# A hybrid of attention and experts on eight cores: every engine's list of work in a new order, woven tile by tile across the images

## What was changed

The lists of all five engines are written out anew. Scores of the next image stand among the gram, expert and down tiles of the one before, and `combine` is turned among the first expert tiles. `USES` follows TensorE's new order; `SUMS` is the same. `shuffle` is cut into four `move_blocks` of four transfers each, all still issued by SyncE, in a new order among the loads, spreads and stores. `spread_combine` is cut into a store and four loads, and `store_result` into halves. `down` runs one group of two experts at a time. TensorE starts with nine, and before the first queries three more, matmuls of 128 columns on a constant. `load_tokens(0)` stands behind `load_image(2)`. The weights are split in three places instead of one. The arithmetic of the outputs is the same. The new code, cut, in the order SyncE, TensorE, VectorE (lines that go away are left out in most of it, as the kernel above has them):

```diff
+USES = [
+    ("groups", 0), ("fold_queries", 0), ("fold_values", 0), ("query", 0), ("value", 0), (("scores", 0), 0),
...
+    (("scores", 6), 2), (("scores", 7), 2), (("gram", 7), 0), ("query", 3), ("normed2", 0), ("cosine", 1),
+    ("router", 0), ("shared", 0), ("combine", 0), ("attended", 2), (("expert", 0, 0), 0), ("value", 3),
+    (("expert", 0, 1), 0), (("scores", 0), 3), (("expert", 0, 2), 0), (("expert", 0, 3), 0), (("expert", 1, 0), 0),
+    (("expert", 1, 1), 0), (("expert", 1, 2), 0), (("gram", 0), 1), (("expert", 1, 3), 0), (("scores", 1), 3),
+    (("gram", 1), 1), (("scores", 2), 3), (("gram", 2), 1), (("gram", 3), 1), (("scores", 3), 3), (("gram", 4), 1),
+    (("scores", 4), 3), (("gram", 5), 1), (("scores", 5), 3), (("gram", 6), 1), (("scores", 6), 3), (("gram", 7), 1),
+    (("scores", 7), 3), ("cosine", 2), ("normed2", 1), ("router", 1), ("shared", 1), ("attended", 3),
...
+            load_tokens(2)
+            move_blocks(2, 1, 1)
+            move_blocks(2, 2, 1)
+            move_blocks(2, 2, 3)
+            move_blocks(2, 2, 2)
+            move_blocks(2, 3, 1)
+            move_blocks(2, 2, 0)
+            move_blocks(2, 3, 3)
+            move_blocks(2, 3, 0)
+            move_blocks(2, 3, 2)
+            spread_store(0)
+            spread_load(0, 0, 0)
+            spread_load(0, 1, 0)
+            spread_load(0, 0, 1)
+            spread_load(0, 1, 1)
+            load_tokens(3)
+            store_result(0, 0)
+            for i in range(0, 3):
+                move_blocks(3, 0, i)
+            move_blocks(3, 1, 2)
+            move_blocks(3, 1, 3)
+            move_blocks(3, 1, 1)
+            move_blocks(3, 0, 3)
+            move_blocks(3, 1, 0)
+            move_blocks(3, 2, 3)
+            move_blocks(3, 2, 0)
+            store_result(0, 1)
+            move_blocks(3, 3, 1)
+            move_blocks(3, 2, 1)
+            move_blocks(3, 2, 2)
+            move_blocks(3, 3, 2)
+            move_blocks(3, 3, 0)
+            move_blocks(3, 3, 3)
+            spread_store(1)
+            spread_load(1, 0, 0)
+            spread_load(1, 0, 1)
+            spread_load(1, 1, 0)
+            spread_load(1, 1, 1)
+            store_result(1, 0)
+            store_result(1, 1)
...
+            def down(n, k, q):
+                if q == 0:
+                    eng.wait_ge(total_read[k], SUM_PLACE["down", n])
+                    slot, before = place(n, "shared")
+                    eng.wait_ge(slot_read[slot], before + 1)
+                    for j in range(TK):
+                        eng.matmul(total[k][:, tile(j)], shared_hidden[:, tile(k * TK + j)], shared_down[:, :],
+                                   start=(j == 0), stop=False, skip_group_check=True)
+                eng.wait_ge(hidden_done[k], Q * n + q + 1)
                 for j in range(TK):
+                    last = eng.matmul(total[k][:, tile(j)], hidden[:, q, tile(k * TK + j)], routed_down[:, q, :],
+                                      start=False, stop=(q == Q - 1 and j == TK - 1), skip_group_check=True)
+                if q == Q - 1:
+                    last.then_inc(total_filled[k], 1)
+
+            def warm_up(times):
+                eng.wait_ge(constants_set, CONSTANTS)
+                for _ in range(times):
+                    eng.matmul(total[K - 1][:, 0:P], ident[:, :], ident[:, :], start=True, stop=True)
+
...
+            warm_up(9)
             group_means(0)
             fold_queries()
             fold_values()
+            warm_up(2)
+            warm_up(1)
             queries(0)
             project_values(0)
+            for i in range(0, 3):
+                scores(0, i)
+            turn_weights(0)
+            scores(0, 3)
+            turn_weights(1)
+            attend(0, 0)
+            turn_weights(2)
             group_means(1)
+            scores(0, 4)
...
+            for i in range(0, 4):
+                attend(2, i)
             turn_normed2(0)
+            attend(2, 4)
+            turn_cosine(1, 0)
+            turn_cosine(1, 1)
+            route(0)
+            attend(2, 5)
+            shared(0)
+            attend(2, 6)
+            attend(2, 7)
+            turn_combine(0)
             turn_attended(2, 0)
+            expert(0, 0, 0)
             turn_attended(2, 1)
             project_values(3)
+            expert(0, 0, 1)
+            scores(3, 0)
+            expert(0, 0, 2)
+            expert(0, 0, 3)
+            down(0, 0, 0)
+            down(0, 0, 1)
+            for i in range(0, 3):
+                expert(0, 1, i)
+            gram(1, 0)
+            expert(0, 1, 3)
+            scores(3, 1)
+            down(0, 0, 2)
+            down(0, 0, 3)
+            gram(1, 1)
+            scores(3, 2)
+            for i in range(0, 3):
+                down(0, 1, i)
+            gram(1, 2)
+            gram(1, 3)
+            down(0, 1, 3)
+            scores(3, 3)
+            gram(1, 4)
+            context_tile(1, 0)
+            scores(3, 4)
+            gram(1, 5)
+            scores(3, 5)
+            for i in range(1, 4):
+                context_tile(1, i)
             gram(1, 6)
+            scores(3, 6)
             gram(1, 7)
+            context_tile(1, 4)
+            scores(3, 7)
+            for i in range(5, 8):
+                context_tile(1, i)
+            attend(3, 0)
+            attend(3, 1)
+            turn_cosine(2, 0)
+            attend(3, 2)
+            attend(3, 3)
             turn_normed2(1)
+            attend(3, 4)
+            turn_cosine(2, 1)
+            route(1)
+            shared(1)
+            attend(3, 5)
             turn_attended(3, 0)
+            attend(3, 6)
+            attend(3, 7)
+            expert(1, 0, 0)
             turn_attended(3, 1)
+            expert(1, 0, 1)
+            expert(1, 0, 2)
+            turn_combine(1)
+            expert(1, 0, 3)
+            expert(1, 1, 0)
+            expert(1, 1, 1)
+            gram(2, 0)
+            expert(1, 1, 2)
+            gram(2, 1)
+            gram(2, 2)
...
+            for i in range(1, 4):
+                expert(2, 0, i)
+            for i in range(0, 4):
+                expert(2, 1, i)
             turn_normed2(3)
-            down(2, 0)
+            down(2, 0, 0)
+            down(2, 0, 1)
             route(3)
-            down(2, 1)
-            experts(3)
-            down(3, 0)
-            down(3, 1)
+            down(2, 0, 2)
+            down(2, 0, 3)
+            shared(3)
+            for i in range(0, 4):
+                down(2, 1, i)
+            turn_combine(3)
+            for i in range(0, 4):
+                expert(3, 0, i)
+            expert(3, 1, 0)
+            expert(3, 1, 1)
+            down(3, 0, 0)
+            expert(3, 1, 2)
+            expert(3, 1, 3)
+            for i in range(1, 4):
+                down(3, 0, i)
+            for i in range(0, 4):
+                down(3, 1, i)
...
+            combine_picks(0)
+            shared_gated(0)
+            add_attended(2, 0)
+            add_attended(2, 1)
+            ln1_stats_half(2, 0)
+            gated(0, 0, 0)
+            normed1_half(1, 0)
+            gated(0, 0, 1)
+            row_max(3, 0)
+            gated(0, 0, 2)
+            gated(0, 0, 3)
+            gated(0, 1, 0)
+            transpose_blocks(3, 0)
+            gated(0, 1, 1)
+            gated(0, 1, 2)
+            normed1_half(1, 1)
+            weigh(0, 1, 0)
+            gated(0, 1, 3)
+            weigh(0, 1, 1)
+            write_result(0, 0)
+            weigh(0, 1, 2)
+            row_max(3, 1)
+            weigh(0, 1, 3)
+            row_max(3, 2)
+            transpose_blocks(3, 1)
+            ln1_stats_half(2, 1)
+            write_result(0, 1)
+            transpose_blocks(3, 2)
+            row_max(3, 3)
+            ln1_variance(2)
+            transpose_blocks(3, 3)
+            row_max(3, 4)
+            cosine_tokens(2)
+            row_max(3, 5)
+            row_max(3, 6)
+            transpose_blocks(3, 4)
+            transpose_blocks(3, 5)
+            row_max(3, 7)
+            transpose_blocks(3, 6)
+            invert_rows(1)
+            transpose_blocks(3, 7)
+            divide(3, 0)
+            add_context(1, 0)
+            add_context(1, 1)
+            ln2_stats_half(1, 0)
+            ln2_stats_half(1, 1)
+            ln2_variance(1)
+            normed1_half(2, 0)
+            normalise2(1)
+            normed1_half(2, 1)
+            normed2_lo(1)
+            cosine_lo(2, 0)
+            cosine_lo(2, 1)
+            logits_less_max(1)
+            pick_experts(1)
+            combine_picks(1)
+            shared_gated(1)
...
```

More of the change, by code:

```diff
@@ L30 @@
 SLOTS = 3
[L31 to L55, removed]
@@ L58 @@
[L58 to L65, removed]
@@ L378, in _ @@
-            for n in range(BATCH - 2, BATCH):
-                spread_combine(n)
-                store_result(n)
+            load_tokens(0)
+            move_blocks(1, 0, 1)
+            move_blocks(1, 0, 0)
```

(271 more changed lines are left out.)

561 lines of the change are left out of this document (294 added, 267 removed).

## What the kernel has to compute

```python
h = _group_norm(x, gn_w, gn_b).reshape(B, C, H * W)
qkv = jnp.einsum('oc,bcn->bon', qkv_w, h) + qkv_b[None, :, None]
attn = jax.nn.softmax(jnp.einsum('bcn,bcm->bnm', q, k) * scale, axis=-1)
h = jnp.einsum('bcm,bnm->bcn', v, attn)
x = x + (jnp.einsum('oc,bcn->bon', proj_w, h) + proj_b[None, :, None]).reshape(B, C, H, W)
t = _to_tokens(x)
# _L1_attn_ref(_ln_t(t)):
xn = x / (jnp.linalg.norm(x, axis=-1, keepdims=True) + EPS)
scores = jnp.einsum('bid,bjd->bij', xn, xn)
weights = jax.nn.softmax(scores * scores, axis=-1)
t = t + jnp.einsum('bij,bjd->bid', weights, x)
# _L1_ffn_ref(_ln_t(t), ...):
shared_out = jax.nn.silu(x_flat @ shared_gate) * (x_flat @ shared_up) @ shared_down
probs = jax.nn.softmax(x_flat @ router, axis=-1)
topk_scores, topk_idx = jax.lax.top_k(probs, TOP_K)
gate = jax.nn.silu(jnp.einsum('nd,edh->enh', x_flat, W_gate))
y = jnp.einsum('enh,ehd->end', gate * up, W_down)
t = t + shared_out + jnp.einsum('ne,end->nd', combine, y)
```

## The kernel as it stood

| | |
|---|---|
| measured, median of 2 | 437.01 us |
| profiled execution, its own time | 437.72 us |
| span of the profiled core (slowest of 8) | 436.0 us (others 427.3 to 435.9) |
| TensorE busy / idle | 364.4 us (84%) / 71.6 us |
| VectorE, ScalarE, GpSimd busy | 233.6, 175.0, 57.5 us |
| mean granted clock of TensorE on this core | 0.933 |
| queue of SyncE: 192 block moves | 0.59 us and more each to issue, 2.0 us from issue to landing |
| attend (32 tiles) / context (32 tiles) | 70.6 / 60.6 us busy |
| matmuls of 512 columns in a row | a start every 0.23 us, six to a score or gram tile |

### Profiler output for the unedited kernel

One profiled execution on the slowest core, in us unless ns is written; L12 is line 12 of the kernel. 1 busy time (PEld: TensorE's weight loads), 2 busy tenths in 40 slices (PEclk: granted clock), 3 DMA queues, 4 the chain that ended last, 5 costly groups with the idle time before them and its releaser, 6 DMA issues. The chain is left out here.

```text
span 436.0 us, 6076 instructions; the slowest of 8 cores (427.3 to 436.0 us)
## 1 busy us (share of the span) xinstructions
PE 364.4 (84%) x2277; PEld 321.7 (74%) x2277; DVE 233.6 (54%) x593; ACT 175.0 (40%) x256; POOL 57.5 (13%) x56
## 2 busy tenths in 40 slices
PE   2898995698999496799999285789999997778967
PEld 2777884687799495677899285667799996668756
DVE  4554586853798642866195370477330416746413
ACT  3377342156762211439642201046937723131310
POOL 2200000520202030024000110005200010122030
PEclk9999999699999798999999778889999999688979
DMA  3600134542035440025015443005300000072072
GB/s 78 175 3 2 50 71 100 144 93 78 1 80 139 102 96 21 1 66 132 27 52 137 101 93 78 2 0 136 85 24 2 2 0 2 4 157 61 27 165 78
DMA packets 27630, 29.02 MB, mean 67 GB/s; under 512 B 7184, under 2 KB 20944, under 8 KB 27600
## 3 DMA queue, kind: packets, MB, share of 16 engines
q1 hardware_dynamic: 26624, 28.30, 26.9%
q10 hardware_dynamic: 976, 0.33, 0.4%
HBM read 13.80 MB, written 2.23 MB: 37 GB/s over the span
## 5 line engine op out<-in xcount | busy, mean ns | idle before, releaser
L752 PE MATMUL total<-e0T,values 128*128 128x128 f32 x512 | 70.6, 304 | 26.7 <-issue 15.5
L752 PEld LDWEIGHTS total<-e0T,values 128*128 128x128 f32 x512 | 69.3, 219 | 28.8 <-issue 15.9
L797 PEld LDWEIGHTS total<-x,e 128*128 128x128 f32 x512 | 60.3, 192 | 1.8 <-issue 0.2
L797 PE MATMUL total<-x,e 128*128 128x128 f32 x512 | 60.6, 275 | 0.0
L505 ACT ACTIVATE e<-slot,negmax 128x1024 f32<-128x1024 f32 x32 | 35.7, 1115 | 58.5 <-DVE negmax L1017 58.0
L1017 DVE TENSOR_REDUCE negmax<-slot 128x1 f32<-128x1024 f32 x32 | 38.8, 1214 | 16.9 <-PE slot L681 16.6
L851 PE MATMUL total<-routed_down,e0T 128*128 128x128 f32 x256 | 36.3, 307 | 7.9 <-POOL e0T L411 7.8
L851 PEld LDWEIGHTS total<-routed_down,e0T 128*128 128x128 f32 x256 | 34.4, 219 | 9.4 <-POOL e0T L411 8.6
L1025 DVE STREAM_TRANSPOSE blocks<-e 128x1024 f32<-128x1024 f32 x24 | 29.3, 1231 | 20.8 <-DMA e0T<-blocks 20.8
L529 ACT ACTIVATE e<-slot 128x1024 f32<-128x1024 f32 x32 | 32.5, 1015 | 17.3 <-PE slot L681 17.3
L531 ACT ACTIVATE e<-e 128x1024 f32<-128x1024 f32 x32 | 33.9, 1059 | 1.0
(11 more groups left out here) (172 smaller groups left out, 598.0 us busy)
## 6 DMA issues: line engine op xcount, KB each, us to landing
e0T<-blocks SPq DMA_DIRECT2D x192, 64.0 KB, 2.0
e0T<-combine_scratch SPq DMA_DIRECT2D x32, 256.0 KB, 7.8
image<-in_x SPq DMA_DIRECT2D x8, 256.0 KB, 2.9
imageT<-in_x_tokens SPq DMA_DIRECT2D x4, 512.0 KB, 4.0
out<-tokens SPq DMA_DIRECT2D x8, 256.0 KB, 2.0
e<-in_L_ffn_W_gate SPq DMA_DIRECT2D x1, 256.0 KB, 5.4
e<-in_L_ffn_W_up SPq DMA_DIRECT2D x1, 256.0 KB, 5.8
routed_down<-in_L_ffn_W_down SPq DMA_DIRECT2D x4, 64.0 KB, 2.2
```

Of the source, the lines that this page charges most:

```text
L752: last = eng.matmul(total[k][:, tile(j)].rearrange("p (a j) -> p a j", a=QUADS), values[:, m, :], exps[:, m], start=(m == 0), stop=(m == T ...
L797: last = eng.matmul(total[k][:, tile(j)], e1[:, t, tile(i)], x1[n % 2][:, t, :], start=(t == 0 and j == 0), stop=(t == T - 1 and j == TK - ...
```

## On the chip

Change in run time: -14.4%.

The changed kernel took 375.42 us (median of 11 runs) against 437.72 us (10 runs): the ratio is 0.856, 95% interval 0.853 to 0.859, or some 62 us less.

What follows compares the result with a forecast made beforehand. The prediction took TensorE to bound the kernel. Gains of 20 (moves), 9 (other long waits), 3 (smaller waits), 4 (clock) and 1.5 (warm-up), less 5 of new waits, made 32.5 us, hence 404.5 us, range 393 to 420.

Steps and rivals of the forecast that it cites:

- That TensorE bounds the kernel and that time comes from its idleness and its clock: Whole kernel: TensorE computes for 364.4 of 436.0 us; time can only come from 71.6 us of idleness and lower-clock stretches.
- 20 of 22.9 us of waits for moves: Before `attend`, where TensorE waits 15.5 and 7.4 us for exponentials in SyncE's queue: 20 us expected back.
- 9 of the 16.2 us of waits at the expert tiles and `down`: Expert tile waiting for the slot `shared` holds (8.4 us), `down` for weighted hidden values (7.8): 9 us expected back.
- 3 us of the smaller waits: TensorE's waits other than the longest ones at `attend`, an expert tile and `down`: 3 us expected back.
- 5 us of new waits: Cost of the finer weave: new waits on slots that ScalarE and VectorE free in one fixed order, 5 us.
- 4 us of slower clock: On TensorE, the lowered clock goes where idleness goes: 4 us expected back.
- 1.5 us by the warm-up: At the start, warm-up matmuls shorten first queries and values, at 0.63 instead of 0.40 us a matmul, by 1.5 us.
- The way to the other side: One late tile in VectorE's order or SyncE's queue stalls all behind: 40 us new waits, about 444 us; slower 0.04.

## Review

### Why the prediction was wrong

The prediction forecast faster, at 404.5 us with a range of 393 to 420; it took 375.42 us. The direction and the first cause were right, the size was half, because two terms of the sum were far too small: the many small waits (3 us taken, 19 came back) and the clock (4 us taken, 10 to 19 came back). The main cause of the measured outcome is that the new order fills TensorE's waits almost everywhere: 50.2 of the 63.8 us of span are idleness of TensorE (71.6 to 21.4 us). They are 18.5 us before `attend`, 14.8 at expert and `down` tiles, 19.1 of small waits and 2.9 others, less 5.1 of new waits. The other 13.6 us are busy time (364.4 to 350.8 us), for the most part because its matmuls ran at the full clock for more of the time. The largest single part is that the block moves are hidden. With the moves made cheap (4 transfers for a pair of tiles instead of 16, the exchange between partitions left out), the old order took 408.5 us instead of 438.7 and the new one 372.5 instead of 375.4: 27 of the 62 us.

- **That TensorE bounds the kernel and that time comes from its idleness and its clock: right.** Its share of the span rose from 84% to 94%.
- **20 of 22.9 us of waits for moves: right.** The trace shows 4.4 us left. The mechanism holds too, with one link more: with the scores of image 3 put back behind the grams of image 1 and all else new, the moves began 17 us later, a wait of 12.8 us came back and the kernel took 390.3 us. The prediction did not see how TensorE was held up there: not by the data, but by the bank whose sums VectorE read only after transposes that stood for the moves.
- **9 of the 16.2 us of waits at the expert tiles and `down`: too small.** 14.8 us came back (waits of 8.4 and 7.8 us became 0.5 and 0.9). The prediction had no row for the 7 us that it held back. With the end of the kernel alone put back in the old order, the waits of 4.6 and 7.0 us returned and it took 383.1 us, 7.7 more.
- **3 us of the smaller waits: the step that failed first.** Outside the first matmul, the kernel before had 22.2 us of them, 0.4 to 3.7 us in total at each line, and the prediction never added them up. 3.1 us are left, so 19 came back. In each of them TensorE stood for one tile that ScalarE or VectorE (once GpSimd) had still in hand, and the new order shows that other matmuls could run meanwhile.
- **5 us of new waits, on slots that ScalarE and VectorE free late: the amount came true, the reason in part.** There are two, before `turn_normed2`. The one of 1.4 us is for the normalised tokens themselves, which VectorE was still computing, and not for a slot. That of 3.7 us ended on a slot that VectorE freed at 325.7 us, but those tokens were ready only at 325.1, so without the slot some 3 us of it would have stayed. That the sum met 5 us is luck.
- **4 us of slower clock: the other failed step.** TensorE's busy time fell by 13.6 us, with 5.3 us of warm-up matmuls in it, so the old matmuls took 18.9 us less. Not all of that is shown to be the clock: the busy time of each microsecond times the share of the clock that was not granted adds up to 20.5 us before and 10.8 after, which makes some 10 us, and leaves out the slow matmuls at the very start, where the record says 1.00. The rest is not taken apart. `attend` shows it best: 512 records of 304 ns in the mean became 512 of 277 ns, 9.3 us of busy time. The prediction took its 4 us without a sum, though the page had ten slices of 40 with a granted clock below 9 tenths; after the change there are three. In the old order, cheap moves took 22 us from the waits before `attend` and 5.2 us from the busy time (364.4 to 359.1). The Trainium skill, "TensorE: Matmul & The Clock Gate", section "What's actually happening", says that the lowered clock is the state of rest and that activity releases it; the windows here agree in kind: 0.66 in the 10 us in which TensorE worked for 0.6 us, 1.00 over `attend` of image 3 once it had no long wait.
- **1.5 us by the warm-up: open by the time, and true on some cores only.** Without the warm-up the kernel took 376.7 us against 375.4, and the intervals of the ratios overlap; the quickest executions, 373.2 us with it and 376.3 without, point to a gain. With it, the first queries run at 0.40 us a matmul on three of the eight cores and at 0.63 on the other five, the slowest core among them; without it at 0.63 on all. The prediction took it for all cores. From the matmul on the group statistics to the first scores the three cores gained some 2 us and the slowest 0.7. The statistics came no earlier, as forecast: that matmul starts at 6.7 to 8.7 us on the eight cores before and at 7.0 to 8.5 after.
- **The way to the other side, a late tile in one list that stalls all behind it:** it did not occur in the change, but it is real. With SyncE's old order alone put back under the new lists, the kernel took 399.8 us. An expectation written before that run, that the queue's order is worth at most some 11 us, fell. Of the 24 us 21 were two loads and not the moves: with only image 3 loaded one pair of moves earlier and its tokens ahead of two stores and a pair of moves, the same coarse queue took 378.3 us. The Trainium skill says in "DMA: Bandwidth & Descriptors", section "Anatomy of one DMA — SWDGE (gpsimd) path", that a wait on a semaphore is made by the sequencer that issues, before it dispatches. The trace fits: under the old queue order the token load was issued at 203.9 us, right behind stores and moves that it had no use for, and before which SyncE stood waiting (84.4 us in all for results to store, 28.2 us for blocks to move).

By measured parts, which overlap and so don't add up: 27 us for hiding the moves, 15 for the early scores of image 3 (mostly the same us), 8 for the end, 24 for the queue's order under the new lists, 0 to 2 for the warm-up. The part beside the moves and the end, some 27 us, is read from the traces, and no run took it alone: it lies in the small waits (19 us), the waits of the expert tiles of the earlier images for the slot that `shared` holds (3.8 us) and their clock.

### What to carry to other kernels

Where one engine bounds and yet stands for 16% of the span, add up all its waits, the many short ones too, before a share of them is called recoverable: here a tile-by-tile weave took 19 of 22 us of the short ones, for the work to fill them lay further down the same list. Add to it what the clock loses behind each wait, counted over all slices. When the lists of the engines are reordered, the queue's order is part of the same schedule: ask for each load which list now stands on it, and put it ahead of stores and moves that wait for something else.

### What the runs showed of the hardware

Twelve matmuls of 128 columns between 3.3 and some 11.5 us, the same on every core, brought the first queries to full pace on three cores of eight: 0.39 to 0.40 us a matmul on cores 1, 3 and 5, 0.63 on the others. On core 0 the pace rose and was lost again before them: the small matmuls at 8.55 us (0.47 us for two records, 0.77 without the warm-up) were at the higher one, then the granted clock fell to 0.50 from about 10.5 to 17.5 us; TensorE had stood 0.96 us before the small matmuls and 0.36 us among them. With the warm-up the records show 0.50 there in a window in which the run without it shows 1.00, while the matmuls took 0.63 us in both. At the very start the granted clock of the profile is no measure of the pace; the start-to-start time of equal matmuls is. Windows 12 to 14 us, with the warm-up and then without, on the slowest core of each:

```profile
12.00:14.00 2.00, 1.58 (x4) 1.32 (x5) 1.36 (x4) 0.18 (x1) 0.00 (x0) 0.50 0.01 4
```

```profile
12.00:14.00 2.00, 1.92 (x5) 1.56 (x6) 1.04 (x3) 0.00 (x0) 0.00 (x0) 1.00 0.13 28
```

A single wait can cost more in pace than in time. Near the end of the changed kernel TensorE stands 3.7 us before `turn_normed2`, and then is busy for 14 us without a gap at a granted clock of 0.50:

```profile
326.00:340.00 14.00, 14.00 (x65) 13.45 (x64) 5.25 (x10) 3.85 (x4) 0.00 (x0) 0.50 0.00 1
```

At the higher of the two levels the same matmuls would take about half of that (the 16 records of a `down` tile took 3.78 us here and 1.95 to 2.05 around 250 us), so some 7 us lie behind a wait of 3.7. All eight cores have this wait, of 3.2 to 4.0 us, and all fall to 0.50, but not for as long: 7 us on cores 3, 5, 6 and 7, 13.5 to 17.5 us on cores 0, 1, 2 and 4. The busy time times the share of the clock not granted is 3.1 to 3.4 us on the former and 6.8 to 7.9 on the latter: about 5 of the 9 us between core 0 (372.2 us) and core 3 (363.2 us), which run the same list.
